# Attention products all on VectorE, and two expert weighings moved into the next turn's logits

## The edit

The products of the third dilation move from GpSimd to VectorE, for the logits and for the values. VectorE's weighing of the third expert pair, which stood at the end of a turn, now stands behind the first logit product of the next turn; that of the fourth pair moves from behind the first reduction to behind the second product. In turns without attention both stand at the head of the turn.

```diff
--- before.py
+++ after.py
@@ -293,10 +293,8 @@
         halo_zero = sem("halo_zero")
         hb_ready = sem("hb_ready")
         halo_z = sem("halo_z")
-        sp_ready = sem("sp_ready")
         at_ready = sem("at_ready")
         ap_ready = sem("ap_ready")
-        apl_ready = sem("apl_ready")
         av_done = sem("av_done")
         sm_ready = sem("sm_ready")
         ex_ready = sem("ex_ready")
@@ -505,20 +503,10 @@
                 pool.tensor_tensor(s4[:, :, 0, :], s4[:, :, 0, :], s4[:, :, 1, :], ALU.add).then_inc(ysum_done, 1)
 
             def turn(k):
-                if has(k, 0, NCH - 1):
-                    if has(k, 1, NCH):
-                        pool.wait_ge(av_done, k)
-                    pool.wait_ge(uv_saved, upto(k, 2) * CH)
-                    apart(pool, zs_ready, upto(k, 3), True)
-                    logit_products(pool, k, ND - 1).then_inc(sp_ready, 1)
                 if has(k, 3, NCH + 2):
                     summed(k - 3)
                 if has(k, 0, NCH - 4):
                     norm1(k + 3)
-                if has(k, 0, NCH - 1):
-                    pool.wait_ge(uv_saved, upto(k, 3) * CH)
-                    apart(pool, at_ready, k + 1, True)
-                    value_products(pool, k, ND - 1).then_inc(apl_ready, 1)
                 if has(k, 0, NCH - 1):
                     apart(pool, var2, k + 1)
                     norm(r2, nm2, mm2, 1.0 + EPS, EPS2, rstd2)
@@ -950,10 +938,7 @@
                 if k > 0:
                     pe.wait_ge(lg_used, k)
                 for i in range(ND):
-                    if i < ND - 1:
-                        pe.wait_ge(ap_ready, k * (ND - 1) + i + 1)
-                    else:
-                        pe.wait_ge(apl_ready, k + 1)
+                    pe.wait_ge(ap_ready, k * ND + i + 1)
                     for j in range(KW):
                         v = products(i).rearrange("p t k d -> p k t d")[:, j, :, :]
                         last = mm(o, ident[:, :], v, i + j == 0, i == ND - 1 and j == KW - 1)
@@ -1168,13 +1153,11 @@
                 dve.wait_ge(zs_ready, upto(k, 3))
                 dve.wait_ge(uv_saved, upto(k, 2) * CH)
                 for i in range(ND):
-                    if i < ND - 1:
-                        after(own.add(logit_products(dve, k, i)))
-                    else:
-                        dve.wait_ge(sp_ready, k + 1)
+                    t = own.add(logit_products(dve, k, i))
+                    if i < ND - 1 and k > 2:
+                        weigh(k - 3, 2 + i)
+                    after(t)
                     t = own.add(dve.tensor_reduce(lg[:, :, KW * i:KW * i + KW], products(i), AX.X, ALU.add))
-                    if i == 0 and k > 2:
-                        weigh(k - 3, 3)
                 after(t)
                 l3 = lg[:, :, :].rearrange("p t (i k) -> p (t i) k", k=KW)
                 t = own.add(dve.tensor_reduce(mx[:, :], l3, AX.X, ALU.max))
@@ -1201,7 +1184,7 @@
                     .then_inc(at_ready, 1)
                 dve.wait_ge(at_ready, k + 1)
                 dve.wait_ge(uv_saved, upto(k, 3) * CH)
-                for i in range(ND - 1):
+                for i in range(ND):
                     value_products(dve, k, i).then_inc(ap_ready, 1)
 
             def stats2(k):
@@ -1284,6 +1267,7 @@
                 if now:
                     scores(k)
                 elif k > 2:
+                    weigh(k - 3, 2)
                     weigh(k - 3, 3)
                 if has(k, 0, NCH - 4):
                     stats1(k + 3)
@@ -1303,8 +1287,6 @@
                     weights(k - 1)
                 if now:
                     stats2(k)
-                if ex_:
-                    weigh(k - 2, 2)
 
             turns(turn)
```

## What the kernel has to compute

```python
h = concat([tok(x, ...), txt(x_txt, ...)], axis=1)      # (64, 96, 64)
h = h + attn(layernorm(h))
h = h + ffn(layernorm(h))

# attn: for each dilation d of (1, 2, 3), a window of 3 tokens
q, k, v = split(x @ Wqkv[i])
logits = einsum('bnc,bnkc->bnk', q, window(k, d)) * C ** -0.5
outs.append(einsum('bnk,bnkc->bnc', softmax(logits), window(v, d)))
return mean(outs) @ Wproj + bproj

# ffn: 8 experts, all computed, weighed by the softmax of the top 2 (0 elsewhere)
for e in range(8):
    y = y + (gelu(xn @ W1[e] + b1[e]) @ W2[e] + b2[e]) * w_full[..., e, None]
```

## The kernel as it stood

| what | value |
|---|---|
| median of 3 runs | 490.99 us (489.65 to 493.02) |
| the profiled execution | 490.77 us, its span 488.9 us |
| PE busy | 362.9 us (74%) |
| DVE busy | 275.3 us (56%) |
| ACT busy | 194.4 us (40%) |
| POOL busy | 222.3 us (45%) |
| one turn, from 329.90 to 353.40 us | PE 18.88, DVE 17.62, ACT 13.00, POOL 14.19 us busy |

### One profiled run, no edit

How to read it: one execution, slowest core, us unless ns; L and a number is a source line. 1 busy time by engine, 2 the same in 40 slices (tenths; PEclk the granted TensorE clock), 3 DMA queues, 4 the chain that set the end, 5 groups by cost and what they waited for, 6 DMA issues and landing times.

```text
span 488.9 us, 7173 instructions
## 1 busy us (share of the span) xinstructions
PE 362.9 (74%) x2484; PEld 229.7 (47%) x2484; DVE 275.3 (56%) x860; ACT 194.4 (40%) x406; POOL 222.3 (45%) x254
## 2 busy tenths in 40 slices
PE   2999978887673365488787878787887877868872
PEld 2988457787663124254343525252535342424320
DVE  1114134557644145867586777777786879695321
ACT  0200312233231442348464555556464625252651
POOL 6701001543463343634556474738383828181432
PEclk9999999688965556679999999999999999898997
DMA  6700223422000000000000000000000000000000
GB/s 241 221 1 1 80 96 154 162 84 82 3 1 0 1 0 0 1 0 1 1 11 1 13 0 13 1 11 1 11 1 12 0 12 1 11 0 12 12 5 16
DMA packets 7943, 15.60 MB, mean 32 GB/s; under 512 B 4004, under 2 KB 6052, under 8 KB 7396
## 3 DMA queue, kind: packets, MB, share of 16 engines
q1 hardware_dynamic: 5698, 14.59, 8.7%
q10 hardware_dynamic: 1698, 0.43, 0.4%
q0 software_dynamic: 512, 0.13, 0.2%
HBM read 13.51 MB, written 1.64 MB: 31 GB/s over the span
## 4 chain that ended last, share of the span: by engine, by line
PE 41%; DVE 34%; POOL 8%; issue 7%; ACT 7%; DMA 1%; SPq 0%; POOLq 0%; DVEq 0%; ACTq 0%
PE PS L727 37%; DVE img L356 7%; DVE lg L1175 6%; POOL rt L444 5%; DVE img L360 5%; DVE img L1260 3%; PE PS L944 2%; POOL rt L442 2%; ACT reg L634 1%; DVE reg L1096 1%; DVE ss L1113 1%; DMA img<-in_img 1%; ACT img L664 1%; ACT zall L641 1%; DVE at L1192 1%
## 5 line engine op out<-in xcount | busy, mean ns | idle before, releaser
L664 ACT ACTIVATE img<-PS,b 128x512 f32<-128x512 f32 x96 | 60.4, 681 | 24.5 <-PE PS L727 24.4
L727 PE MATMUL PS<-z2T,w1g 64*128 64x512 f32 x192 | 54.5, 640 | 17.7 <-ACT img L664 17.7
L727 PE MATMUL PS<-img,w 128*64 128x512 f32 x192 | 52.2, 622 | 16.2 <-DVE img L1260 16.2
L727 PE MATMUL PS<-img,ident 128*128 128x256 f32 x216 | 57.2, 426 | 6.3 <-DVE img L360 4.5
L475 POOL TENSOR_SCALAR nm<-mm 128x4 f32<-128x4 f32 x24 | 6.6, 273 | 112.8 <-DVE mm L1217 99.1
L727 PEld LDWEIGHTS PS<-img,ident 128*128 128x128 f32 x216 | 45.4, 216 | 22.9 <-issue 14.2
L1260 DVE TENSOR_TENSOR img<-PS,wf 128x512 f32<-128x512 f32 x48 | 32.8, 684 | 29.0 <-PE PS L944 29.0
L672 ACT ACTIVATE img<-PS,b2c 128x512 f32<-128x512 f32 x48 | 32.9, 685 | 30.4 <-PE PS L727 30.4
L442 POOL TENSOR_SCALAR rt<-ss 128x8 f32<-128x8 f32 (+2 forms) x24 | 8.2, 342 | 78.4 <-DVE ss L1113 77.2
L944 PE MATMUL PS<-ident,img 128*128 128x128 f32 x192 | 31.3, 286 | 13.8 <-ACT img L672 13.8
L356 DVE TENSOR_TENSOR img<-reg,zall 128x768 f32<-128x768 f32 x24 | 37.3, 1553 | 6.9 <-ACT zall L641 6.9
(11 more groups left out here) (161 smaller groups left out, 682.3 us busy)
## 6 DMA issues: line engine op xcount, KB each, us to landing
img<-in_img SPq DMA_DIRECT2D x4, 1024.0 KB, 8.8
ids<-idrows SPq DMA_DIRECT2D x4, 960.0 KB, 4.3
zall<-idrows SPq DMA_DIRECT2D x4, 960.0 KB, 5.5
out<-hall SPq DMA_DIRECT2D x24, 64.0 KB, 2.0
w<-in_w SPq DMA_DIRECT2D x3, 256.0 KB
idg<-in_ids,tok POOLq DMA_INDIRECT x16
wqkvT<-in_wqkvT ACTq DMA_DIRECT2D x1, 144.0 KB
wbd<-in_wemb ACTq DMA_DIRECT2D x8, 2.0 KB
```

Of the source, the lines that this page charges most:

```text
L664: act.activation(hT[:, e % NHT, :, :], PS[:, 2 + e % 2, :].rearrange("p (t n) -> p t n", t=CH), ACT.Gelu, bias=b1[:, e:e + 1]).then_inc(h_ ...
L727: return pe.matmul(out, lhsT, rhs, start=start, stop=stop, skip_group_check=True)
```

## Timing with the edit

Faster: a run takes 0.51% less time than it did.

The changed kernel took 488.75 us (484.47 to 490.34, 17 runs) against 490.99 us before (489.28 to 493.02, 17 runs): a ratio of 0.9949, with a 95% interval of 0.9928 to 0.9971. The medians are 2.24 us apart; by the ratio it is about 2.5 us faster. The profiled execution took 488.12 us.

What follows compares the result with a forecast made beforehand. VectorE's chain between its waits was taken to bound each turn; -1.47 + 0.70 + 0.35 = -0.42 us a turn, about 5 us in twelve, gave 486.0 us, range 480.5 to 491.5.

Steps and rivals of the forecast that it cites:

- the most likely class: Whole kernel: faster by over 1%, chance 0.46; within 1% had 0.43 and slower by over 1% had 0.11.
- The sum: Per turn of the loop: -1.47 + 0.70 + 0.35 = -0.42 us, about 5 us in twelve turns.
- twelve like turns: Whole loop: -0.42 us in each turn gives about 5 us in twelve; filling and draining taken as unchanged.
- VectorE's chain: Between value-product additions: weigh pair three, logits, attend, weigh pair one; what VectorE saves between its waits, the turn saves.
- VectorE's 2.30 us wait: Head of the turn, idle for pair three's transposes: the first logit product falls into it, -1.47 us with the third product added.
- the term of 0.7 us: Second and third logit products: GpSimd's sums, starting earlier, meet them, sometimes ahead of them, taking back 0.7 us a turn.
- the 1.8 us that were forecast: GpSimd's first sum: free of its product, GpSimd starts it about 1.8 us earlier.
- The attention part: Value products: VectorE's third adds 0.95 us, GpSimd's goes, the small difference takes perhaps 0.15 us alone: +0.35 us a turn.

## Review

### Why the prediction was right within its range, and where its sum failed

- The time forecast was 486.0 us with 480.5 to 491.5 as the range. Measured were 488.75 us: the direction held, about half of the gain came, and the most likely class, faster by over 1%, did not occur.
- That the time fell into the range is in part luck. The sum expected about 0.42 us from each of twelve like turns; the full turns gave nothing, and the gain came from the last three turns, which the sum did not tell from the others.
- It was said that VectorE's chain, from the weighing of the third pair to that of the first, sets a full turn. That is shown: with GpSimd's three sums left out, which nothing in the turn waited for but VectorE's operations that they held up, the changed kernel's turn fell from 23.60 to 22.59 us. The 3.9 us between the residual addition and the third pair's weighing, which waits there for TensorE's transposes, are the same before and after.
- It was said that the first logit product would fall into VectorE's 2.30 us wait and no longer be held up by GpSimd's, worth 1.47 us (2.42 us off the chain, 0.95 us for the third product onto it). The mechanism is shown: the product ran in 0.93 us inside the wait, and with the weighings moved alone a turn fell from 23.55 to 22.87 us and the kernel from 491.03 to 485.45 us.
- The step that failed is the term of 0.7 us for the collisions of GpSimd's sums with VectorE's later products. It measured 1.33 us: 0.60 at the second product (1.55 us against 0.95), 0.42 at the third (1.37), and 0.31 at the subtraction of the maximum (0.74 against 0.43), which the sum had left out. The main cause of the missing gain in the full turns is this: GpSimd, relieved of its product, begins its sums ahead of VectorE's products in place of behind them. The first sum began 4.88 us after the residual addition in place of 6.10, so 1.2 us earlier and not the 1.8 us that were forecast. Without the sums the change is worth 0.73 us in a full turn; with them it is worth nothing (23.60 against 23.55 us).
- The Trainium skill, page "SBUF — State Buffer", section "Who interferes with whom", says that a VectorE instruction with two inputs in SBUF and a GpSimd instruction that reads SBUF contend for a shared port pair, that this pair is an exclusive lock, and that the order of issue decides which of the two blocks. The trace agrees: the products with two such inputs took 1.55 and 1.37 us beside a sum of 1.27 or 1.26 that began ahead of them, and the first sum took 1.99 us before the change, when it began behind a product; the reductions, which have one input, took 0.94 to 0.95 us whether a sum ran or not.
- The attention part was put at +0.35 us in a turn: the third value product, less what a small difference no longer waits behind GpSimd's product. It measured +0.28: from the first value product to the weighing behind it 3.39 us pass, against 3.11 before. With the measured terms the sum of a turn is -1.47 + 1.33 + 0.28 = +0.14 us, near the +0.05 us of the trace.
- It was wrong to multiply one turn by twelve. In turns 9 to 11 GpSimd has no chunk to normalise, so its value product used to start with VectorE's pair and stretch it to 3.11 us; three products of VectorE alone take 2.70, and they begin earlier. There the weighing that lets TensorE go on comes 2.7 us earlier in all. With the change in these three turns only the kernel took 484.24 us, 6.3 us less than before; with it in the other nine only, 494.3 us, 3.8 us more. The difference of the two is the 2.5 us of the whole change.
- The clock has a part in both. With the change in the last turns only, those three turns fell by 6.0 us in the profile: 2.7 by VectorE's earlier weighings, and about 2.9 in value matmuls of turns 10 and 11 that ran at a higher granted clock (5.62 and 5.57 us before, 4.15 there). The whole change has the same earlier weighings, but its three turns fell by 3.7 us only, at a granted clock of 0.85 and 0.92 in turns 10 and 11 against 0.93 before. What sets the clock there, and what the 3.8 us of the other nine turns are made of, no run here shows: a full turn there is only 0.05 us longer and turn 2 0.30 us.

### What to carry to other kernels

When work moves off GpSimd, list what GpSimd does next and at what moment of VectorE's chain that now falls: here the relieved engine's sums came earlier and took back 0.78 us in each turn (1.01 us of cost against 0.23). Try the halves of a change by themselves: moving the weighings alone gave 485.45 us, against 488.75 with the products as well. And do not multiply the gain of one full turn over turns with other neighbours: the full turns gained nothing here, the last three 3.7 us together.

### What the runs showed of the hardware that I had not expected

- An operation of 36 elements per partition can wait nearly as long as a whole sum of 1.27 us takes: the subtraction of the maximum took 0.20 us with the sums left out, 0.74 us in the changed kernel and 1.18 us with the weighings alone, depending on where GpSimd's sum stood.
- The same three turns can be granted a different clock with the same work of VectorE. TensorE's clock has two levels, 1.2 and 2.4 GHz, and the mean granted in turns 10 and 11 was 0.93 and 0.93 of the full one before, 1.00 and 1.00 with the change in the last turns only, and 0.85 and 0.92 with the change in all turns, though VectorE was some 0.9 us earlier in a turn in both of these. Turn 11 took 23.94, 21.44 and 21.76 us. With the change in the last turns only, the clock was worth as much in that profile (2.9 us) as the work that was saved (2.7 us).
- Runs of one and the same kernel spread by some 4 us, and in the kernel before the granted clock goes with it: 488.8 us at 0.910 and 493.1 us at 0.892. In the kernel with the change in the first nine turns only it did not: 494.1 us at 0.906, 493.4 us at 0.892.
